# The twelve probability transposes of an attention stage put together behind the output projection

**Trace summary.** The page is one execution under the profiler, slowest core; times in us unless marked ns, Lnnn a source line. Parts: engine busy times, 40 slices in busy tenths (PEclk is TensorE's granted clock), DMA queues, the critical chain, the costliest instruction groups (busy, mean ns, idle before and its releaser), DMA issues. The chain is left out here.

```text
span 1081.5 us, 17296 instructions
## 1 busy us (share of the span) xinstructions
PE 996.4 (92%) x5043; PEld 836.0 (77%) x5043; DVE 800.3 (74%) x1692; ACT 521.6 (48%) x1192; POOL 516.7 (48%) x495
## 2 busy tenths in 40 slices
PE   5788893689999999999999999999999999999986
PEld 4676662568888888788888878888888888888875
DVE  7696974878787868677787868687878787777635
ACT  3555553344544554454545444544455555545522
POOL 2264877365364545354445535463546354433303
PEclk9789997899999999999999999999999999999998
DMA  4044887220000011011001110110011010001022
GB/s 164 1 146 141 307 297 257 77 58 21 30 30 21 20 30 40 13 41 30 21 11 40 31 32 2 49 30 20 21 30 30 21 36 27 6 4 39 10 88 78
DMA packets 34518, 63.50 MB, mean 59 GB/s; under 512 B 4892, under 2 KB 5808, under 8 KB 34424
## 3 DMA queue, kind: packets, MB, share of 16 engines
q1 hardware_dynamic: 31680, 56.08, 16.2%
q0 software_dynamic: 2096, 6.04, 1.9%
q10 hardware_dynamic: 648, 0.23, 0.1%
HBM read 52.09 MB, written 10.24 MB: 58 GB/s over the span
## 5 line engine op out<-in xcount | busy, mean ns | idle before, releaser
L1061 POOL TENSOR_TENSOR ropes<-ropes 128x512 f32<-128x512 f32 x80 | 104.4, 1305 | 232.3 <-DVE ropes L1221 232.3
L1136 ACT ACTIVATE pr<-PS,nmax 128x384 f32<-128x384 f32 x256 | 146.6, 580 | 122.1 <-DVE nmax L1236 122.0
L1148 ACT ACTIVATE pT_hi<-PS 128x512 fp32r<-128x512 f32 x192 | 107.1, 593 | 161.1 <-PE PS L1371 161.1
L1257 DVE TENSOR_TENSOR pT_lo<-PS,pT_hi 128x512 fp32r<-128x512 f32 x192 | 126.8, 688 | 56.4 <-ACT pT_hi L1148 55.0
L62 PE MATMUL PS<-xT_hi,wp_hi 128*128 128x512 f32 x384 | 150.4, 392 | 5.1 <-DVE ropes L1221 3.7
L64 PE MATMUL PS<-xT_hi,wp_lo 128*128 128x512 f32 x384 | 151.3, 394 | 0.2 <-issue 0.2
L63 PE MATMUL PS<-xT_lo,wp_hi 128*128 128x512 f32 x384 | 150.9, 393 | 0.0
L1221 DVE TENSOR_TENSOR ropes<-PS,sin 64x512 f32<-64x512 f32 x160 | 110.2, 689 | 5.0
L1371 PE MATMUL PS<-ident,pr 128*128 128x128 f32 x768 | 106.1, 274 | 6.3 <-issue 5.2
L1371 PEld LDWEIGHTS PS<-ident,pr 128*128 128x128 f32 x768 | 88.5, 140 | 29.2 <-issue 17.9
L62 PE MATMUL PS<-wo_hi,oT_hi 128*128 128x512 f32 x256 | 105.7, 413 | 0.0
(11 more groups left out here) (252 smaller groups left out, 2267.0 us busy)
## 6 DMA issues: line engine op xcount, KB each, us to landing
raw<-in_attn_w SPq DMA_DIRECT2D x80, 256.0 KB, 2.7
raw<-in_expert_w SPq DMA_DIRECT2D x32, 256.0 KB, 5.2
x<-in_expert_w SPq DMA_DIRECT2D x28, 256.0 KB, 4.8
x<-in_x SPq DMA_DIRECT2D x16, 256.0 KB, 4.9
expert_out<-y SPq DMA_DIRECT2D x15, 256.0 KB, 3.8
xn_spill<-xn SPq DMA_DIRECT2D x8, 256.0 KB, 2.6
x_spill<-x SPq DMA_DIRECT2D x8, 256.0 KB, 3.3
x<-x_spill SPq DMA_DIRECT2D x8, 256.0 KB, 5.4
```

Source lines behind the costliest of these rows:

```text
L1061: pool.tensor_tensor(full[m % 2][:, :], full[m % 2][:, :], rot[m % 2][:, :], ALU.add).then_inc(roped, 1)
L1136: act.activation(pr[par][:, h, :], PS[:, SC[h], 0:WIN], ACT.Exp, bias=nmax[par][:, h:h + 1], scale=-1.0, accum_out=rsum[par][:, h:h + 1]). ...
L1148: act.activation(pT[0][:, c, :], PS[:, bank, :], ACT.Copy).then_inc(pT_hi, 1)
L1257: dve.tensor_tensor(pT[1][:, c, :], PS[:, bank, :], f32(pT[0][:, c, :]), ALU.subtract).then_inc(pT_lo, 1)
```

**Starting point.**

| what | value |
|---|---|
| timed runs, median | 1085.3 us |
| span of the profiled execution | 1081.5 us |
| TensorE busy, whole span | 996.4 us (92%) |
| VectorE, ScalarE, GpSimd busy | 800.3, 521.6, 516.7 us |
| 600 to 1040 us: TensorE busy | 435.86 us of 440.00, granted clock 1.00 |
| 600 to 1040 us: VectorE, ScalarE, GpSimd busy | 325.18, 218.34, 197.85 us |
| one probability transpose (L1371), mean of 768 | 274 ns (they overlap) |
| ScalarE's rope copy (L1120) in the stage from 605.17 to 619.27 us | starts 619.05, 0.63 us |
| ScalarE's next weight split (L1111) there | starts 620.07, 0.62 us |
| a stage of two full fillers, of two half ones | 605.17 to 619.27, 619.27 to 630.31 us |

**Task.**

```python
q = q * cos + _rotate_half(q) * sin
k = k * cos + _rotate_half(k) * sin
k = jnp.repeat(k, H // KV, axis=1)
v = jnp.repeat(v, H // KV, axis=1)
scores = jnp.einsum('bhqd,bhkd->bhqk', q, k) / jnp.sqrt(jnp.asarray(D, q.dtype))
band = jnp.abs(i - j) < WINDOW
scores = jnp.where(band[None, None], -jnp.inf, scores)
attn = jax.nn.softmax(scores, axis=-1)
out = jnp.einsum('bhqk,bhkd->bhqd', attn, v)
return out.transpose(0, 2, 1, 3).reshape(B, S, H * D) @ Wo.T
```

**Modification.** The third chunk of transposes moves from a bank used in turn to bank 2, where the scores of head 2 are computed, and the other two have a bank each (3 and 4). The chunks are turned in the order 2, 0, 1, all twelve transposes behind the output projection. ScalarE's and VectorE's evictions of them move to the start of the next stage, in front of the exponentials and between the maxima, and the values' high and low copies follow them. The scores of head 2 wait for the low half of the third chunk.

```diff
@@ -939,9 +939,11 @@
         HALF = DH // 2
         SCALE = float(np.float32(1.0) / np.sqrt(np.float32(DH)))
 
-        SC, TW, OB = (0, 1, 2, 0), 3, 7
-
-        WB0, KQ0, PT0, WD0, WF0 = RAW_SLOTS, 2, 2, NT, 1
+        SC, TW, OB = (0, 1, 2, 0), (3, 4, 2), 7
+        TURN_ORDER = (2, 0, 1)
+
+        WB0, KQ0, WD0, WF0 = RAW_SLOTS, 2, NT, 1
+        CHUNKS = TB - 1
 
         V_, ALL, FRONT, BACK = NPROJ - 1, range(KD), range(KD // 2), range(KD // 2, KD)
         FILLERS = {0: ((0, ALL), (1, ALL)), 1: ((2, ALL), (3, ALL)), 2: ((4, FRONT), (4, BACK)), 3: ((V_, FRONT), (V_, BACK))}
@@ -977,9 +979,6 @@
         def kq_before(p, j):
 
             return kq_count(p, j - 2) if j >= 2 else kq_count(p - 1, j + GQ - 1)
-
-        def turned_bank(pp, i, c):
-            return TW + ((TB - 1) * (TB * pp + i) + c) % 2
 
         def following(pp, i):
@@ -1140,12 +1139,11 @@
                 act.wait_ge(small_full, t + 1)
                 act.activation(kept.small[:, t, :], PS[:, PJ + t % 2, 0:SMALL], ACT.Copy).then_inc(small_done, 1)
 
-            def turned_high(gg, pp, i, chunks):
+            def turned_high(gg, pp, i):
                 s = TB * (PP * gg + pp) + i
-                for c in chunks:
-                    bank = turned_bank(pp, i, c)
-                    act.wait_ge(pT_full, (TB - 1) * s + c + 1)
-                    act.activation(pT[0][:, c, :], PS[:, bank, :], ACT.Copy).then_inc(pT_hi, 1)
+                for n, c in enumerate(TURN_ORDER):
+                    act.wait_ge(pT_full, CHUNKS * s + n + 1)
+                    act.activation(pT[0][:, c, :], PS[:, TW[c], :], ACT.Copy).then_inc(pT_hi, 1)
 
             def out_high(gg, pp, i):
                 s = TB * (PP * gg + pp) + i
@@ -1155,22 +1153,19 @@
             def turn(gg, last):
                 for pp, i, stage_follows, pair_follows in stages(last):
                     smalls = small_products(pp, i, last)
+                    turned_high(gg, pp, i)
+                    if i == 0:
+                        value_high(gg, pp)
                     if stage_follows:
                         exps(gg, *following(pp, i), range(GQ))
                     if smalls:
                         small_out(smalls[0])
                     out_high(gg, pp, i)
-                    if i == TB - 1 and pair_follows:
-                        value_out(gg, pp + 1)
-                    if stage_follows:
-                        turned_high(gg, *following(pp, i), (0, 1))
                     for j in ROPES[i]:
                         if j is not None and pair_follows:
                             rope_high(gg, pp + 1, j)
-                    if stage_follows:
-                        turned_high(gg, *following(pp, i), (2,))
                     if i == TB - 1 and pair_follows:
-                        value_high(gg, pp + 1)
+                        value_out(gg, pp + 1)
                     if smalls:
                         small_out(smalls[1])
                     for tile in splits(gg, pp, i, last):
@@ -1192,22 +1187,15 @@
             exps(0, 0, 0, (0,))
             value_out(0, 0)
             rope_high(0, 0, GQ)
-            exps(0, 0, 0, (1, 2))
-            value_high(0, 0)
-            exps(0, 0, 0, (3,))
-            for r in (NPROJ, NPROJ + 1):
+            exps(0, 0, 0, (1, 2, 3))
+            for r in range(NPROJ, SEQ):
                 split_high(weight_tile(0, 0, r))
-            turned_high(0, 0, 0, (0, 1))
-            for r in (NPROJ + 2, NPROJ + 3):
-                split_high(weight_tile(0, 0, r))
-            turned_high(0, 0, 0, (2,))
             with act.Fori(0, TURNS - 1) as gg:
                 turn(gg, False)
             turn(TURNS - 1, True)
 
         @block.vector
         def _(dve):
-            dve.sem_inc(pT_lo, PT0)
             dve.sem_inc(kq_lo, KQ0)
             dve.wait_ge(table_in, 32)
@@ -1249,12 +1237,10 @@
                     dve.tensor_scalar(pr[par][:, h, :], pr[par][:, h, :], rinv[par][:, h:h + 1], None,
                                       ALU.mult).then_inc(pr_last, 1)
 
-            def turned_low(gg, pp, i, chunks):
-                s = TB * (PP * gg + pp) + i
-                for c in chunks:
-                    bank = turned_bank(pp, i, c)
-                    dve.wait_ge(pT_hi, (TB - 1) * s + c + 1)
-                    dve.tensor_tensor(pT[1][:, c, :], PS[:, bank, :], f32(pT[0][:, c, :]), ALU.subtract).then_inc(pT_lo, 1)
+            def turned_low(gg, pp, i, n):
+                s, c = TB * (PP * gg + pp) + i, TURN_ORDER[n]
+                dve.wait_ge(pT_hi, CHUNKS * s + n + 1)
+                dve.tensor_tensor(pT[1][:, c, :], PS[:, TW[c], :], f32(pT[0][:, c, :]), ALU.subtract).then_inc(pT_lo, 1)
 
             def out_low(gg, pp, i):
                 s = TB * (PP * gg + pp) + i
@@ -1271,8 +1257,17 @@
             def turn(gg, last):
                 for pp, i, stage_follows, pair_follows in stages(last):
                     ra, rb = ROPES[i] if pair_follows else (None, None)
+                    turned_low(gg, pp, i, 0)
+                    turned_low(gg, pp, i, 1)
                     if stage_follows:
-                        maxima(gg, *following(pp, i), (0, 1, 2))
+                        maxima(gg, *following(pp, i), (0,))
+                    turned_low(gg, pp, i, 2)
+                    if stage_follows:
+                        maxima(gg, *following(pp, i), (1,))
+                    if i == 0:
+                        value_low(gg, pp)
+                    if stage_follows:
+                        maxima(gg, *following(pp, i), (2,))
                         inverses(gg, *following(pp, i), 0)
                         maxima(gg, *following(pp, i), (3,))
                     if ra is not None:
@@ -1283,13 +1278,7 @@
                     out_low(gg, pp, i)
                     if rb is not None:
                         rope(gg, pp + 1, rb)
-                    if stage_follows:
-                        turned_low(gg, *following(pp, i), (0, 1))
                     accumulate(gg, pp, i)
-                    if stage_follows:
-                        turned_low(gg, *following(pp, i), (2,))
-                    if i == TB - 1 and pair_follows:
-                        value_low(gg, pp + 1)
 
             for j in range(NPROJ - 1):
                 rope(0, 0, j)
@@ -1304,8 +1293,6 @@
             maxima(0, 0, 0, (3,))
             inverses(0, 0, 0, 1)
             norm_last(0, 0, 0)
-            value_low(0, 0)
-            turned_low(0, 0, 0, range(TB - 1))
             with dve.Fori(0, TURNS - 1) as gg:
                 turn(gg, False)
             turn(TURNS - 1, True)
@@ -1334,6 +1321,11 @@
                     ins = pe.transpose(PS[:, PJ + V_ % 2, t * P:(t + 1) * P], vT[:, t * P:(t + 1) * P], ident[:, :])
                 ins.then_inc(v_turned, 1)
 
+            def turned_before(s):
+
+                if not (isinstance(s, int) and s == 0):
+                    pe.wait_ge(pT_lo, CHUNKS * (s - 1) + TURN_ORDER.index(2) + 1)
+
             def scores(gg, pp, i, hs):
                 s, p, b = TB * (PP * gg + pp) + i, PP * gg + pp, pp % BATCH
                 for h in hs:
@@ -1343,6 +1335,8 @@
                         pe.wait_ge(exp_done, GQ * s + 1)
                     elif not (isinstance(s, int) and s == 0):
                         pe.wait_ge(exp_done, GQ * (s - 1) + (GQ if h == 0 else h + 1))
+                    if SC[h] == TW[2]:
+                        turned_before(s)
                     mm3(pe, PS[:, SC[h], 0:WIN], [q[:, h, i * P:(i + 1) * P] for q in qT[b]], keys(b, i),
                         True, True).then_inc(sb_full, 1)
@@ -1359,16 +1353,15 @@
                               [w[:, k % 2 * SMALL_PAD:(k % 2 + 1) * SMALL_PAD] for w in kept.small_w[k // 2]], k == 0, k == KD - 1)
                 ins.then_inc(small_full, 1)
 
-            def turn_weights(gg, pp, i, chunks):
+            def turn_weights(gg, pp, i):
                 s, par = TB * (PP * gg + pp) + i, (TB * pp + i) % 2
-                if chunks[0] == 0:
-                    pe.wait_ge(pr_first, 2 * s + 2)
-                    pe.wait_ge(pr_last, 2 * s + 2)
-                for c in chunks:
-                    bank = turned_bank(pp, i, c)
-                    pe.wait_ge(pT_lo, PT0 + (TB - 1) * s + c - 1)
+                pe.wait_ge(pr_first, 2 * s + 2)
+                pe.wait_ge(pr_last, 2 * s + 2)
+                if not (isinstance(s, int) and s == 0):
+                    pe.wait_ge(pT_lo, CHUNKS * s)
+                for c in TURN_ORDER:
                     for h in range(GQ):
-                        ins = pe.transpose(PS[:, bank, h * P:(h + 1) * P], pr[par][:, h, c * P:(c + 1) * P], ident[:, :])
+                        ins = pe.transpose(PS[:, TW[c], h * P:(h + 1) * P], pr[par][:, h, c * P:(c + 1) * P], ident[:, :])
                     ins.then_inc(pT_full, 1)
 
             def values(gg, pp, i):
@@ -1376,10 +1369,10 @@
                 s, p = TB * (PP * gg + pp) + i, PP * gg + pp
                 pe.wait_ge(v_lo, p + 1)
```

(18 more changed lines are left out.)

**Forecast.** TensorE, busy 435.9 of 440 us, was taken to bound the second block, so added waits lengthen the kernel. 2.0 + 2.6 - 0.3 = 4.3 us a pair, over 15 pairs about 64 us, gave 1149 us, range 1117 to 1173.

**Outcome.** Run time went up by 6.1%.

The changed kernel takes 1148.96 us (median of four runs, 1147.74 to 1153.15), the kernel before 1084.19 us beside it. The ratio is 1.0608, with a 95% interval of 1.0578 to 1.0638: 65 us slower. The span of the profiled execution is 1146.6 us.

The account below looks back on a forecast made before the run.

Parts of the forecast that it names:

- the two waits it named: TensorE, second block: output projection waiting for oT_lo, 2.0 us a pair, and head 2's scores waiting for the third chunk, 2.6.
- The scores of head 2 wait for the third chunk: Bank 2, second block: waits of about 0.65, 0.9 and 1.05 us in three of four stages, 2.6 us a pair.
- The output projection waits for oT_lo: Projection standing in the transposes' place: 0.61 us more in two long stages, 0.40 in two short, 2.0 us a pair.
- One group instead of two: Twelve transposes in one group on TensorE: one change between kinds of matmul fewer, about 0.09 us saved a stage (estimate).
- the case that both waits stay hidden: New VectorE and ScalarE order brings oT_lo and third chunk early; only savings remain, 1069 us; chance of faster 0.04.
- 0.32 us in each long stage: The eight transposes' late start behind VectorE's normalisation in the two long stages of a pair, saved in 32 stages.

**Why the prediction was right in its time and partly wrong in its reasons.**

The prediction was 1149 us, the result 1148.96 us. It was right that TensorE bounds the second block and that what it waits there makes the kernel longer: its busy time between 600 and 1040 us fell from 435.9 to 412.0 us at an unchanged clock (mean 1.00), with the same number of matmuls in the whole kernel. It was not right that the two waits it named are two causes whose costs add up.

The main cause of the 65 us is the program order of ScalarE and VectorE around the moved evictions, with the projection's position. With the third chunk copied early on ScalarE, the transposes put back ahead of the output projection, the third chunk's subtraction ahead of VectorE's accumulation of the projection, and the maximum of head 0 ahead of the other chunks' subtractions, the kernel took 1084.07 us beside 1082.03 us before the change (ratio 1.0012, interval 0.9993 to 1.0031), although the shared bank and the group of twelve stayed. How much each of these needs the others is shown for one order only: the place of the transposes gave nothing alone (1149.12 us) and 15 us with the copy early (1136.63 to 1121.52 us). The last two edits were not run without it.

Point by point:

- *The scores of head 2 wait for the third chunk, whose copy stands behind ScalarE's rope copy and splits, 2.6 us a pair.* Right in mechanism, and right in size on average: 2.75 us. The scores of heads 0 to 2 took 1.65 us before; in the four stages of a pair they took 0.03, 0.64, 0.94 and 1.15 us more (forecast: none in one stage, 0.65, 0.9 and 1.05 in the others). These are averages over two kinds of pair, which differ in the number of splits ahead of the copy; by kind and stage it was from 0.03 to 1.40 us more. In the timeline the rope copy starts at 649.70, a split at 650.24, the third chunk's copy at 650.76, its subtraction at 651.37 and the scores of head 2 at 652.12. Each split ahead of the copy was worth about 0.52 us. The way from the copy's start to the subtraction's end was 1.30 us, as forecast (1.31), but TensorE went on 0.05 us behind it, not 0.24.
- *The output projection waits for oT_lo, the low half of the product with the values, 2.0 us a pair.* The wait came, but it was mis-sized and it is no cause of its own. It measured 1.3 us a pair instead of 2.0: 0.42 to 0.49 us more in the long stages (two full fillers, which are projections of the next pair), 0.22 in the short ones (two half fillers). The size failed in one term: the prediction let the projection go on 0.24 us after VectorE's end, as the transposes had, and it goes on after 0.05 us. And with the transposes alone put back ahead of the projection this wait vanished, yet the kernel took 1149.12 us: the same. The wait for oT_lo fell from 18.1 us to nothing over the whole kernel, and the wait for the third chunk grew from 29.1 to 50.5 us. The reason is that in the stages with splits the chain to the scores of head 2 begins at the end of oT_lo itself: the filler's rope (the rotary products) on VectorE, its sum on GpSimd, the rope copy on ScalarE, the splits, the chunk's copy, its subtraction. It does not move when TensorE does. In the stage without a rope, VectorE's accumulation of the later projection held the subtraction instead. So the prediction called a wait "nearly certain" that was there, but whose removal gives nothing while that chain stands.
- *One group instead of two saves 0.09 us a stage.* Wrong: nothing was saved. Transposes and projection took 4.04 us in a long stage and 3.98 in a short one before, and 4.09 in both after. In the kernel that recovered the time, with no wait left at the scores in the long stages, transposes, projection and the scores of heads 0 to 2 took 5.70 us there, as before. The first matmul behind a group of transposes takes about 0.09 us longer to the next start, but a group is also cheaper than its transposes at 0.11 us each: four took 0.35 us, eight 0.79, twelve 1.23, each some 0.08 us less. One group less loses this too. I had counted the end of a group and not its beginning. The forecast for the case that both waits stay hidden, 1069 us, rested on this saving and on 0.32 us in each long stage; no kernel here came below the time before the change.
- *Sum.* 2.0 + 2.6 - 0.3 = 4.3 us was forecast. Measured were 1.3 + 2.75 + 0.3 = 4.35 us. An error of 0.7 us too much and two of 0.6 and 0.15 us too little cancelled. The hit to a tenth of a microsecond is luck.
- *What was not foreseen.* A second brake lay hidden behind the first. With the third chunk's copy alone moved early, all of the wait at head 2 went (the scores of heads 0 to 2 took 1.65 to 1.68 us) but the kernel still took 1136.63 us, 12 us less, where 42 had been expected once the wait was seen in the profile. The scores of head 3 then waited up to 1.0 us for the exponential of head 0 (19.1 us in all), whose maximum stood behind another chunk's subtraction. With the transposes back ahead of the projection as well, VectorE's accumulation, which waits for the projection, stood ahead of the third chunk's subtraction: 0.5 us in three stages of four.

**What to carry to other kernels.**

Before two waits of a saturated engine are added up as causes, follow each back: here, in most stages, the second one's chain began where the first one ended, and removing the first moved its time into the second. When an eviction is moved to where a bank is shared, look at what stands ahead of it in the queue of each engine that evicts, above all instructions that wait for a third engine; two instructions moved on VectorE and one on ScalarE, with the transposes' place, were worth 65 us of 1149. The wait at head 2, priced at 42 us on paper, gave 12 when it was taken away, because another one stood one group behind it. So read the next wait's time as well before pricing the first.

**What the runs showed of the hardware.**

- From VectorE's end to TensorE's next start it was 0.05 us where a three-matmul product waited for a subtraction (646.27 to 646.32), and 0.24 us where the transposes waited for the normalisation (615.00 to 615.24 before the change; 646.03 to 646.27 with the transposes put back). What makes the difference is open: the waiting operation and the releasing one differ both.
- A 128 x 128 fp32 transpose has a mean length of 272 ns in the trace, and twelve in a row take 1.23 us; they start 0.11 us apart. The Trainium skill, "TensorE: Matmul & The Clock Gate", section "Part 4: PE-mode transpose", gives about 275 ns for one in a kernel (of bf16). The length agrees with this trace's 272 ns. What a group costs goes by the spacing.
- In the second block of the changed kernel the granted clock fell once, for 3.4 us to 1.2 GHz, after 1.8 us of idle TensorE at the end of a turn, and the stage took 1.6 us more. The stretch (us, busy times, then the granted clock, 0.66 on average over 5 us):

```profile
678.00:683.00 5.00, 5.00 (x18) 4.22 (x17) 2.98 (x10) 2.02 (x6) 1.15 (x2) 0.66 0.02 3
```

  The kernel before has a gap of the same kind (1.96 us, to 643.97) without such a dip, and so has the changed kernel itself one turn earlier (1.74 us, to 454.87). So the length of the gap alone does not decide it.
